# The order of maxima, scores and minus maxima inside a quad on TensorE

## The diff under test

Before, each score tile and its minus maxima had one side unit between them. Now a quad starts with its first two side units, on the lower and the upper rows; then come the products of two tiles, their minus maxima, the same for the other two tiles, and at the end the last two side units. The matmuls, their sizes, their banks and their waits stay as they were.

```diff
                     for g in range(NQ):
                         if tile_of(g, CB - 1) == (1, CB - 1, 0):
                             pe.wait_ge(rows_loaded, 2 * ROWS * (h + 1))
+                        for i in range(2):
+                            sides(g * CB + i, i)
                         for i in range(0, CB, 2):
                             product(g, i)
-                            sides(g * CB + i, 1)
+                            product(g, i + 1)
                             minus_max(g, i)
-                            product(g, i + 1)
-                            sides(g * CB + i + 1, 0)
                             minus_max(g, i + 1)
+                        for i in range(2, CB):
+                            sides(g * CB + i, i % 2)
```

## What the kernel has to compute

```python
q = split_heads(x @ w_q + b_q, D_K)
k = split_heads(x @ w_k + b_k, D_K)
v = split_heads(x @ w_v + b_v, D_V)
scores = jnp.einsum('bhsd,bhtd->bhst', q, k) * scale
causal = jnp.triu(jnp.ones((S, S), dtype=bool), k=1)
scores = jnp.where(causal, -jnp.inf, scores)
attn = jax.nn.softmax(scores, axis=-1)
out = jnp.einsum('bhst,bhtd->bhsd', attn, v)
```

## The kernel as it stood

| | |
|---|---|
| time, median of 3 runs | 2424.07 us (2423.51 to 2425.12) |
| time of the profiled execution | 2423.58 us |
| its span | 2421.6 us |
| TensorE matmuls, busy | 2370.3 us, 98% |
| VectorE, busy | 1902.8 us, 79% |
| ScalarE, busy | 1417.9 us, 59% |
| maxima on VectorE (L669) | 1273.2 us, 2176 instructions |
| exponentials (L645) | 1113.0 us, 2304 instructions |

### One profiled run, no edit

How to read it: one execution, slowest core, us unless ns; L and a number is a source line. 1 busy time by engine, 2 the same in 40 slices (tenths; PEclk the granted TensorE clock), 3 DMA queues, 4 the chain that set the end, 5 groups by cost and what they waited for, 6 DMA issues and landing times. The chain is left out here.

```text
span 2421.6 us, 41960 instructions
## 1 busy us (share of the span) xinstructions
PE 2370.3 (98%) x15170; PEld 1377.2 (57%) x15170; DVE 1902.8 (79%) x4321; ACT 1417.9 (59%) x2776; POOL 159.1 (7%) x538
## 2 busy tenths in 40 slices
PE   8899999999999999999999999999799999999998
PEld 5544444444444444444444444444488888888887
DVE  6699898898898988988989889886556557556653
ACT  2207777777777777777777777778523333333341
POOL 1000100101101001001010010010100000000000
PEclk9859999999999999999999999999899999999999
DMA  5767314124043141240330422402110011001000
GB/s 187 233 209 196 56 21 76 27 50 76 4 73 56 22 76 32 45 76 9 68 65 12 76 37 40 76 19 76 40 27 10 26 36 36 9 27 35 10 1 18
DMA packets 52461, 137.19 MB, mean 57 GB/s; under 512 B 13296, under 2 KB 28144, under 8 KB 43632
## 3 DMA queue, kind: packets, MB, share of 16 engines
q1 hardware_dynamic: 52256, 134.52, 24.3%
HBM read 72.86 MB, written 36.96 MB: 45 GB/s over the span
## 5 line engine op out<-in xcount | busy, mean ns | idle before, releaser
L669 DVE TENSOR_REDUCE a_part_max<-ps 128x1 f32<-128x512 f32 (+3 forms) x2176 | 1273.2, 636 | 143.9 <-PE ps L751 136.8
L645 ACT ACTIVATE a_probs<-ps 128x512 f32<-128x512 f32 (+3 forms) x2304 | 1113.0, 568 | 450.6 <-PE ps L816 447.9
L751 PE MATMUL ps<-k_stack,q_stack 64*128 64x512 f32 (+3 forms) x2304 | 882.5, 438 | 10.1 <-DMA qk_parts<-p_hi 7.3
L816 PE MATMUL ps<-a_row_max,a_ones 33*128 33x512 f32 (+3 forms) x2304 | 758.3, 401 | 0.0
L807 PE MATMUL ps<-q_stack,k_stack 64*128 64x512 f32 (+3 forms) x2304 | 744.0, 406 | 3.5 <-DMA a_row_max<-a_neg_rows 3.5
L807 PEld LDWEIGHTS ps<-q_stack,k_stack 64*128 64x128 f32 x2304 | 372.4, 186 | 481.6 <-ACT a_probs L645 442.8
L776 PE MATMUL ps<-a_probs,v_all 128*32 128x512 f32 (+2 forms) x4608 | 592.8, 569 | 0.2
L751 PEld LDWEIGHTS ps<-k_stack,q_stack 64*128 64x128 f32 x2304 | 421.1, 190 | 214.0 <-DVE a_part_max L669 150.1
L816 PEld LDWEIGHTS ps<-a_row_max,a_ones 33*128 33x128 f32 x2304 | 408.8, 185 | 20.2 <-issue 6.2
L1207 PE MATMUL ps<-q_stack,ffn_h 128*128 128x512 f32 x1024 | 400.7, 391 | 0.0
L1207 PE MATMUL ps<-k_stack,ffn_h 128*128 128x512 f32 x1024 | 398.7, 389 | 0.0
(11 more groups left out here) (84 smaller groups left out, 1246.1 us busy)
## 6 DMA issues: line engine op xcount, KB each, us to landing
k_stack<-qk_parts SPq DMA_DIRECT2D x120, 128.0 KB, 4.8
q_stack<-qk_parts SPq DMA_DIRECT2D x120, 128.0 KB, 6.1
q_stack<-q_stack SPq DMA_DIRECT2D x30, 512.0 KB, 4.2
k_stack<-k_stack SPq DMA_DIRECT2D x30, 512.0 KB, 6.6
qk_parts<-p_hi SPq DMA_DIRECT2D x8, 1024.0 KB, 4.5
qk_parts<-p_lo SPq DMA_DIRECT2D x8, 1024.0 KB, 7.5
ffn_h<-raw_h SPq DMA_DIRECT2D x2, 4096.0 KB, 14.3
p_xin<-in_x SPq DMA_DIRECT2D x8, 512.0 KB, 8.7
```

Of the source, the lines that this page charges most:

```text
L645: nc.scalar.activation(probs[:, n % N_PROBS, c0:TOK], ps[:, PSUM_SCORES + n % N_SCORES, c0:TOK], ACT.Exp, scale=SCALE).then_inc(probs_made, 1)
L669: last = nc.vector.tensor_reduce(part_max[:, sb_, t0 // TOK:t0 // TOK + 1], ps[:, bank, col:col + w - on], AX.X, ALU.max)
L751: mm = nc.tensor.matmul(ps[:, bank, col:col + w], q_st[rows, sb_ * P:(sb_ + 1) * P], k_st[rows, t0:t0 + w], start=True, stop=True)
L816: nc.tensor.matmul(ps[:, PSUM_SCORES + n % N_SCORES, c0:TOK], ones[low], row_max[low, half * 2 + j % 2, c0:TOK], start=False, stop=True).t ...
```

## Measured

Run time stayed within half a per cent, up by 0.22%.

| | before | after |
|---|---|---|
| time, median of 11 runs | 2424.99 us (2423.51 to 2426.85) | 2430.13 us (2426.88 to 2434.71) |
| ratio of the two | | 1.0022, 95% interval 1.0013 to 1.0032 |
| profiled execution | 2423.58 us | 2426.88 us |
| its span | 2421.6 us | 2425.0 us |
| idle ahead of a maximum's weight load, put down to VectorE (L751 <- L669, L674) | 173.3 us, 561 times | 456.2 us, 739 times |

The change costs 5.1 us, 0.22%, and the times spread over 7.8 us where those of before spread over 3.3. The execution that was profiled is the quickest of the eleven after the change: its mean granted clock is 0.979, that of the other ten is 0.976 or 0.977.

The account below looks back on a forecast made before the run. It took full quads as bound by a TensorE-VectorE loop of 2.71 us; gains of 3 us (last head), at most 9 us (other 15) and 1.5 us (turning) were put together at 4.5 us: 2419.5 us, between 2408 and 2431.

Parts of the forecast that it names:

- I count 0.1 us of gain per head: Turning of the minus maxima at a head's end, some 0.4 us later in its quad: 0.1 us gain per head, 1.5 us.
- The gain of quads with few or no maxima: Two score tiles always side by side, a step about 0.23 us less: 3 us in last head, at most 9 in others.
- I expect that loop to stay at 2.71 us: Full attention quads: the loop between TensorE and VectorE sets the period, 2.71 us, so most of the time doesn't move.
- The way to the slower side: Second maximum waits for reduction of the previous quad's third: 0.1 us in half of 576 quads, 29 us, about 2449 us.

## Afterwards

### Why the prediction was wrong

It said 2419.5 us, 4.5 us faster than before; the kernel took 2430.13 us, 5.1 us slower, inside its range (2408 to 2431) but on the other side. The main cause: the new order puts three rare kinds of work where they hold up the scores or run with nothing beside them. The load of the next head's keys, which now meets a quad that starts with its user, costs 5.0 us, the turns 5.4 us and the first head's start 2.9 us. Against these 13.3 us the other quads give back about 8 us. This last figure is what the measured 5.1 us leave over; the traces show 6.9 us of it, 6.6 us in heads 1 to 14 and 0.3 us in the last. The price of the start was measured by bringing it alone into the kernel before; taking it alone out of the changed kernel left that 4.9 us above the kernel before instead of 5.1 us, so that the three prices simply add up isn't shown.

**The load of the next head's keys: not in the sum at all.** The prediction had no term for it. The second maximum of quad 7 is the first work on the next head's keys, and those come by a DMA whose parts land 4.2 to 8.4 us after their issue; the last part is issued some 7 us before quad 7 in both kernels. With the new order the lead in the median head fell from 7.3 to 6.9 us and the unit moved 0.34 us forward to the start of its quad. In one execution three heads took 0.6, 1.6 and 1.0 us longer for quads 7 and 8 than before the change, where the others took 0.12 us less. Issuing that load some 3 us earlier, ahead of eight stores in the same queue, took the changed kernel from 5.1 us above the kernel before to 0.1 us above it, and did nothing that can be measured for the kernel before (0.3 us less). The intervals of the changed kernel without and with that edit, 1.0013 to 1.0032 and 0.9992 to 1.0010, don't overlap. That shows that the late load was a cost of 5.0 us, and that it came with the change. How much of the 5 us is the wait itself and how much the clock isn't settled: in a variant of the changed kernel a load that came 2.33 us late was followed by a granted clock of 0.54 for 3 us, and quads 7 and 8 there took 3 us longer than in the other heads; the quickest execution of the changed kernel, which was the profiled one, had a mean clock of 0.979 and the others 0.976 or 0.977. The Trainium skill, in "TensorE: Matmul & The Clock Gate", section "HAM oscillation — how this bites in real kernels", tells of the same chain, a wait for a DMA and then matmuls at half the clock. The trace just named agrees in the chain, though the waits there were of about 3 to 5 us and this one was of 2.33 us. Nor is it settled what in the new order makes the load late. It isn't the order of quad 7 by itself: putting that quad alone into the old order left the wait in place (2429.81 us), and putting it alone into the new order cost nothing in the median (2423.62 us). In head 10, the worst, the load was issued 7.1 us ahead of quad 7 before the change, 6.3 us ahead after it and 5.8 us ahead with quad 7 alone put back, in one execution of each.

**"I count 0.1 us of gain per head" at the head's end.** This is the step that failed with the largest certain price. The prediction saw that the turn would come later in quad 33, feared only the DMA behind it, and set a gain of up to 0.2 us per quad against that. The DMA was no cost: the three quads that follow the turn, 34, 35 and the next head's 0, changed by 0.000, 0.000 and -0.038 us. What costs is the turn's own quad: it uses all rows of TensorE, so nothing runs beside it, and in the new order a maximum next to it is left alone too, the first of quad 9 and the last of quad 33. Quad 33 took 0.19 us longer and quad 9, whose turn the prediction didn't price, 0.17 us: 0.36 us per head, some 5.4 us in 15 heads, and putting these two quads into the old order, with the load issued early, took 5.4 us off. In the sum, 1.5 us of gain stood where the turns cost 5.4 us. The Trainium skill, in "TensorE: Matmul & The Clock Gate", section "The mechanism", says that a weight load is pulled ahead of running matmuls when its group of rows doesn't conflict with theirs, or when it goes to the background weight buffer. The trace agrees with the first: the loads of two maxima on different rows start together, while the load of the turn in quad 9, which takes all rows, starts 0.43 us after that of the first maximum and the load behind it 0.33 us later, before the change as after it.

**The gain of quads with few or no maxima: it isn't there.** The prediction expected 3 us in the last head and up to 0.2 us in three or four quads of the others. The quads with one maximum at a head's end changed by 0.01 us or less, and the last head took 88.14 us against 88.43. TensorE did save time in some quads, and then waited for ScalarE in the next: a product's weight load waited 0.27 us for it. In the last head after the change eight exponentials are worked off in one go, then comes a wait of 0.39 us: 4.60 us for two quads, which took 4.59 us before (exponentials starting at 1667.88 and 1672.47). The prediction compared the period with ScalarE's busy time and left out the way round: a product needs the bank of the tile four before it, and so waits for ScalarE.

**"I expect that loop to stay at 2.71 us": right, and better by a little.** Full quads took 2.70 us, 0.012 us less each, and quads 7 and 8 together 0.12 us less. Over a head this makes the 0.47 us by which the median head with old turn quads is shorter than before (95.95 against 96.42 us), 6.6 us in 14 heads. The prediction took it for nothing, and it is the larger part of what the other quads give back. Why these quads are shorter isn't shown.

**The way to the slower side: the mechanism was right, the size and the place weren't.** The prediction named the second maximum, now at the quad's start, waiting for the reduction of the third of the quad before, at 0.1 us in half of the 576 quads. In most full quads nothing of it is seen: the first products start 0.11 us into the quad. In quad 8 of every head they start 0.51 us into it, since the second maximum waits for VectorE, but quads 7 and 8 together still took 0.12 us less than before. It cost time in the first head's first quads, where no values stand between the first two quads: waits of 1.08 and 1.36 us, and a clock that rose from 1.2 to 2.4 GHz later. It had stood at 1.2 GHz for 81.9 us ahead of that rise, in the traces of all six kernels with the new start, and for 78.5 us or less in the five with the old one. Bringing the new order into these three quads alone cost 2.9 us (ratio 1.0013, 1.0004 to 1.0022).

### What to carry to other kernels

Before moving an instruction ahead in an in-order engine, list what each one of its kind waits for, the rare ones too: one that meets a late DMA only now and then holds up all that now stands behind it, each time. Where a transfer is issued about as long before its use as it takes to land, an edit of the order can turn waits on and off from one execution to the next, and the spread of the times shows it (here 3.3 us before the change and 7.8 us after it); issue it earlier first, and judge the new order then. An operation that needs the whole array belongs where the least is torn from its partner.

### What the runs showed of the hardware

The same kind of load, 512 KB from one half of a tile's partitions to the other, took 4.2 to 8.4 us from issue to landing in one execution. And one late load could be enough for the clock, or not: with quad 7 alone in the old order TensorE had run at a granted clock of 1.00, was busy 1.34 of 3 us while a load came 2.33 us late, and ran the following 3 us at 0.54. With only the first head's start put back, a wait of 1.68 us at the same place was followed by 0.61 in the next 3 us. In the changed kernel itself a wait of 1.99 us there left the clock at 1.00. The length of the wait alone doesn't tell these apart.
